# A Perceiver-style block on one core: new orders of score tiles and of the hand-over to self-attention, and GpSimd's subtractions in pieces

**Profiler page.** One profiled execution on the slowest core, in us unless ns is written; L12 is line 12 of the kernel. 1 busy time (PEld: TensorE's weight loads), 2 busy tenths in 40 slices (PEclk: granted clock), 3 DMA queues, 4 the chain that ended last, 5 costly groups with the idle time before them and its releaser, 6 DMA issues.

```text
span 129.4 us, 2289 instructions
## 1 busy us (share of the span) xinstructions
PE 109.2 (84%) x866; PEld 86.0 (66%) x866; DVE 66.0 (51%) x212; ACT 63.7 (49%) x137; POOL 42.8 (33%) x46
## 2 busy tenths in 40 slices
PE   5995899879999999999975849577887797899981
PEld 5964688558999999999965526444566586434540
DVE  0762785526834438234765470499965399220312
ACT  3471999724788896332984011277950210515100
POOL 5029999999999911000000010010000310300000
PEclk9999999999999999999999999999999999999999
DMA  3999999940679700000000599999500000000002
GB/s 124 289 392 422 409 385 401 417 167 0 162 324 468 344 5 0 3 0 5 0 0 0 167 476 415 395 486 435 228 3 0 0 0 0 5 0 0 5 0 81
DMA packets 3754, 22.69 MB, mean 175 GB/s; under 512 B 544, under 2 KB 800, under 8 KB 3360
## 3 DMA queue, kind: packets, MB, share of 16 engines
q1 hardware_dynamic: 3744, 22.55, 43.8%
HBM read 22.29 MB, written 0.26 MB: 174 GB/s over the span
## 4 chain that ended last, share of the span: by engine, by line
PE 54%; DVE 17%; POOL 16%; issue 8%; ACT 2%; POOLq 0%; DVEq 0%
POOL k_lo L365 13%; PE bank L853 6%; PE bank L1075 6%; PE bank L857 6%; PE bank L855 5%; PE bank L841 4%; PE bank L913 3%; DVE biased L514 3%; PE bank L879 3%; PE bank L1090 3%; PE bank L899 3%; PE bank L932 2%; POOL rstd L360 2%; DVE aprobsT L525 2%; PE bank L812 2%
## 5 line engine op out<-in xcount | busy, mean ns | idle before, releaser
L853 PE MATMUL bank<-v_hi,p_hi 128*128 128x258 f32 x64 | 19.6, 306 | 2.4 <-DVE p_lo L464 2.3
L360 POOL TENSOR_TENSOR rstd<-vareps,power 128x1 f32<-128x1 f32 x6 | 3.3, 552 | 53.0 <-DVE vareps L423 53.0
L365 POOL TENSOR_TENSOR k_lo<-k_raw,k_hi 128x1024 fp32r<-128x1024 f32 x7 | 16.8, 2413 | 6.6 <-ACT k_hi L645 6.6
L857 PE MATMUL bank<-v_hi,p_lo 128*128 128x258 f32 x64 | 18.0, 282 | 0.0
L855 PE MATMUL bank<-v_lo,p_hi 128*128 128x256 f32 x64 | 17.9, 280 | 0.0
L370 POOL TENSOR_TENSOR v_lo<-v_raw,v_hi 128x1024 fp32r<-128x1024 f32 x8 | 17.3, 2210 | 0.0
L452 DVE TENSOR_SCALAR_CACHE_REDUCE nS<-bank 128x512 f32<-128x512 f32 x16 | 11.0, 691 | 11.3 <-PE bank L814 10.3
L464 DVE TENSOR_TENSOR p_lo<-bank,p_hi 128x512 fp32r<-128x512 f32 x16 | 11.0, 688 | 9.7 <-ACT p_hi L675 9.6
L718 ACT ACTIVATE aprobs<-biased,nmax 128x128 f32<-128x128 f32 (+1 forms) x32 | 14.1, 443 | 3.2 <-DVE nmax L514 3.2
L668 ACT ACTIVATE nS<-nS,shift,nrstd 128x512 f32<-128x512 f32 x16 | 12.4, 807 | 3.9 <-DVE shift L459 3.9
L853 PEld LDWEIGHTS bank<-v_hi,p_hi 128*128 128x128 f32 x64 | 12.0, 188 | 3.4 <-DVE p_lo L464 3.3
(11 more groups left out here) (126 smaller groups left out, 184.2 us busy)
## 6 DMA issues: line engine op xcount, KB each, us to landing
wup_sb<-w_up SPq DMA_DIRECT2D x2, 4096.0 KB, 17.4
v_raw<-ctx_v SPq DMA_DIRECT2D x8, 512.0 KB, 7.1
wdn_sb<-w_down SPq DMA_DIRECT2D x1, 4096.0 KB, 13.6
k_raw<-ctx_t SPq DMA_DIRECT2D x7, 512.0 KB, 6.3
wqkv_sb<-w_qkv SPq DMA_DIRECT2D x1, 768.0 KB, 7.8
k_raw<-ctx_t SPq DMA_DIRECT2D x2, 256.0 KB, 3.1
x_sb<-x_in SPq DMA_DIRECT2D x1, 256.0 KB, 2.7
wproj_sb<-w_proj SPq DMA_DIRECT2D x1, 256.0 KB, 7.9
```

What stands on the lines that cost most here:

```text
L365: nc.gpsimd.tensor_tensor(k_lo[i % KBUF][:, :, :], k_raw[i % KBUF][:, :, :], k_hi[i % KBUF][:, :, :].bitcast(FP32), ALU.subtract).then_inc ...
L853: nc.tensor.matmul(o_bank[b][:, 0:VC], p_hi[:, n % 2, m], v_hi[:, i, m], start=(i == 0 and m == 0), stop=False)
L857: last = nc.tensor.matmul(o_bank[b][:, 0:VC], p_lo[:, n % 2, m], v_hi[:, i, m], start=False, stop=(i == NCH - 1 and m == NT - 1))
```

**Old kernel.**

| | us |
|---|---|
| three runs | 132.82, 137.50, 137.55 (median 137.50) |
| the profiled execution: time, span | 131.55, 129.4 |
| busy PE, DVE, ACT, POOL | 109.2, 66.0, 63.7, 42.8 |
| granted TensorE clock | 1.00 to 110 us and beyond, 0.97 in the last 10 us |
| score tiles 0 to 15 | 6.7 to 33.9 |
| start to start of matmuls in the score stage | 0.23 |
| start to start of value tiles, 34 to 50 us | 1.87 |
| values of query block 1 done | 71.9 |
| head scores of query block 1 start | 82.25 |

**Reference program.**

```python
x = x + xattn(layernorm(x), ctx)    # softmax(q @ ctx.T) @ ctx: 256 queries, 4096 keys, width 256, fp32
x = x + attn(layernorm(x))          # 16 heads of 16, causal, ALiBi bias, then w_proj
x = x + moe(layernorm(x))           # 8 experts, the top 32 tokens of each, silu-gated
```

**Modification.** The score tiles come in pairs up to chunk 5; of chunks 6 and 7 block 0 comes first. Within a tile the products with `k_hi` go first and those with `k_lo` last. Key chunk 1 is subtracted by VectorE in halves, chunks 2 to 7 by GpSimd in two pieces each and the value chunks in four, and TensorE waits for the piece that it reads. Small constants are made before these subtractions, and one copy of the bias table moves from VectorE to ScalarE. VectorE, ScalarE and TensorE have new orders where the value tiles of block 1 meet the self-attention. The scores are kept with their sign instead of negated, and two warming matmuls at the start go. Hunks that only rename are left out.

```diff
...
 
-TILES = [(i, b) for i in range(5) for b in range(TB)] + [(i, 0) for i in (5, 6, 7)] + [(i, 1) for i in (5, 6, 7)]
+TILES = [(i, b) for i in range(6) for b in range(TB)] + [(6, 0), (7, 0), (6, 1), (7, 1)]
 LAST_TILE = [max(n for n, (_, b) in enumerate(TILES) if b == block) for block in range(TB)]
 
-WARM_BEFORE_NORM_0 = 9
+WARM_BEFORE_NORM_0 = 7
 WARM_BEFORE_NORM_2 = 8
...
                 last = nc.gpsimd.memset(headscale[:, e:e + 1], HD ** -0.5 / SLOPE8[e])
             last.then_inc(const_step, 1)
+            pool.wait_ge(rel_step, 1)
+            nc.gpsimd.affine_select(out=rel[:, 0], in_=rel[:, 0], compare_op=ALU.is_ge, fill=MASKED, base=P,
+                                    pattern=[[-1, 2 * P]], channel_multiplier=1).then_inc(rel_ready, 1)
+            pool.wait_ge(const_step, 2)
+            nc.gpsimd.affine_select(out=headscale[:, :], in_=headscale[:, :], compare_op=ALU.is_ge, fill=0.0, base=0,
+                                    pattern=[[-HD, HPT]], channel_multiplier=1).then_inc(const_step, 1)
             nc.gpsimd.memset(ones_row[:, :], 1.0).then_inc(consts_ready, 1)
             nc.gpsimd.iota(slot_no[:, :], pattern=[[1, CAP]], base=1, channel_multiplier=0,
                            allow_small_or_imprecise_dtypes=True).then_inc(consts_ready, 1)
+            pool.wait_ge(const_step, 3)
+            nc.gpsimd.affine_select(out=headscale[:, :], in_=headscale[:, :], compare_op=ALU.is_ge, fill=0.0,
+                                    base=HD - 1, pattern=[[HD, HPT]],
+                                    channel_multiplier=-1).then_inc(consts_ready, 1)
...
             def rstd_of(n, b):
                 pool.wait_ge(vareps_ready, TB * n + b + 1)
@@ -361,35 +371,22 @@
                                         ALU.pow).then_inc(rstd_ready, 1)
 
             def split_k(i):
-                pool.wait_ge(k_hi_ready, i + 2)
-                nc.gpsimd.tensor_tensor(k_lo[i % KBUF][:, :, :], k_raw[i % KBUF][:, :, :],
-                                        k_hi[i % KBUF][:, :, :].bitcast(FP32), ALU.subtract).then_inc(k_lo_ready, 1)
+                pool.wait_ge(k_hi_ready, i + 3)
+                for k in range(KC):
+                    nc.gpsimd.tensor_tensor(k_lo[i % KBUF][:, k], k_raw[i % KBUF][:, k],
+                                            k_hi[i % KBUF][:, k].bitcast(FP32), ALU.subtract).then_inc(k_lo_ready, 1)
 
             def split_v(i):
                 pool.wait_ge(v_hi_ready, i + 1)
-                nc.gpsimd.tensor_tensor(v_lo[:, i], v_raw[:, i], v_hi[:, i, :, 0:C].bitcast(FP32),
-                                        ALU.subtract).then_inc(v_lo_ready, 1)
-
-            split_k(1)
+                for m in range(NT):
+                    nc.gpsimd.tensor_tensor(v_lo[:, i, m], v_raw[:, i, m], v_hi[:, i, m, 0:C].bitcast(FP32),
+                                            ALU.subtract).then_inc(v_lo_ready, 1)
+
             pool.wait_ge(power_ready, 1)
             for b in range(TB):
                 rstd_of(0, b)
-            split_k(2)
-            split_k(3)
-            pool.wait_ge(rel_step, 1)
-            nc.gpsimd.affine_select(out=rel[:, 0], in_=rel[:, 0], compare_op=ALU.is_ge, fill=MASKED, base=P,
-                                    pattern=[[-1, 2 * P]], channel_multiplier=1).then_inc(rel_ready, 1)
-            split_k(4)
-            pool.wait_ge(const_step, 2)
-            nc.gpsimd.affine_select(out=headscale[:, :], in_=headscale[:, :], compare_op=ALU.is_ge, fill=0.0, base=0,
-                                    pattern=[[-HD, HPT]], channel_multiplier=1).then_inc(const_step, 1)
-            split_k(5)
-            pool.wait_ge(const_step, 3)
-            nc.gpsimd.affine_select(out=headscale[:, :], in_=headscale[:, :], compare_op=ALU.is_ge, fill=0.0,
-                                    base=HD - 1, pattern=[[HD, HPT]],
-                                    channel_multiplier=-1).then_inc(consts_ready, 1)
-            split_k(6)
-            split_k(7)
+            for i in range(2, NCH):
+                split_k(i)
             for i in range(NCH):
...
                 nc.vector.tensor_scalar(xn[:, b], x_sb[:, b], meanvar[:, b, 0:1], None,
...
-                nc.vector.tensor_tensor(k_lo[0][:, k], k_raw[0][:, k], k_hi[0][:, k].bitcast(FP32),
-                                        ALU.subtract).then_inc(k_lo_first, 1)
-                b = k
+            for b in range(TB):
+                variance_of(b)
+
+            def split_k_half(i, k):
+                dve.wait_ge(k_hi_ready, KC * i + k + 1)
+                nc.vector.tensor_tensor(k_lo[i][:, k], k_raw[i][:, k], k_hi[i][:, k].bitcast(FP32),
+                                        ALU.subtract).then_inc(k_lo_halves, 1)
+
+            def queries_lo(b):
                 dve.wait_ge(q_hi_ready, b + 1)
                 cols = slice(b * P, (b + 1) * P)
                 nc.vector.tensor_tensor(q_lo[:, :, cols], ln0_ps[b], q_hi[:, :, cols].bitcast(FP32),
                                         ALU.subtract).then_inc(q_lo_ready, 1)
-            for b in range(TB):
-                variance_of(b)
+
+            split_k_half(0, 0)
+            queries_lo(0)
+            split_k_half(0, 1)
+            queries_lo(1)
 
             def keep_scores(n):
                 i, b = TILES[n]
                 dve.wait_ge(scores_in_psum, n + 1)
-                nc.vector.tensor_scalar(nS[b][:, i], s_bank[n % 4][:, :], -1.0, None, ALU.mult, ALU.min,
-                                        accum_out=negmax[:, b, i:i + 1]).then_inc(scores_kept, 1)
...
 
             def shift_of(b):
 
                 dve.wait_ge(scores_kept, LAST_TILE[b] + 1)
-                step(nc.vector.tensor_reduce(rowneg[:, b:b + 1], negmax[:, b], AX.X, ALU.min))
-                nc.vector.tensor_scalar(shift[:, b:b + 1], rowneg[:, b:b + 1], rstd[:, b:b + 1], None,
-                                        ALU.mult).then_inc(shift_ready, 1)
+                step(nc.vector.tensor_reduce(rowmax[:, b:b + 1], tilemax[:, b], AX.X, ALU.max))
+                nc.vector.tensor_scalar(shift[:, b:b + 1], rowmax[:, b:b + 1], rstd[:, b:b + 1], -1.0,
+                                        ALU.mult, ALU.mult).then_inc(shift_ready, 1)
 
             def lo_of(n):
                 dve.wait_ge(p_hi_ready, n + 1)
@@ -465,23 +469,15 @@
                                         p_hi[:, n % 2].rearrange("p n q -> p (n q)").bitcast(FP32),
                                         ALU.subtract).then_inc(p_lo_ready, 1)
 
...
-            for n in range(4, 8):
-                keep_scores(n)
-            keep_scores(8)
-            dve.wait_ge(rel_ready, 1)
-            nc.vector.tensor_scalar(rel[:, 1], rel[:, 0], 1.0 / 16, None, ALU.mult)
-            keep_scores(9)
-            for n in range(10, 13):
+            keep_scores(0)
+            split_k_half(1, 0)
+            split_k_half(1, 1)
+            for n in range(1, LAST_TILE[0] + 1):
                 keep_scores(n)
             shift_of(0)
-            keep_scores(13)
-            keep_scores(14)
+            keep_scores(LAST_TILE[0] + 1)
             lo_of(0)
-            keep_scores(15)
+            keep_scores(LAST_TILE[1])
             shift_of(1)
             dve.wait_ge(consts_ready, 3)
             step(nc.vector.tensor_reduce(q_scale[:, :], headscale[:, :].rearrange("p (r u) -> p u r", u=2), AX.X,
@@ -551,27 +547,28 @@
             lo_of(9)
             norm_apply(1, 0, xn1_ready)
             lo_of(10)
+            lo_of(11)
             odd_queries(0)
-            lo_of(11)
             lo_of(12)
+            dve.wait_ge(rel16_ready, 1)
             bias_unit(0, 0)
+            lo_of(13)
             bias_unit(0, 1)
-            lo_of(13)
+            lo_of(14)
             bias_unit(0, 2)
+            lo_of(15)
+            bias_unit(0, 3)
             copy_transposed(0, 0, aprobsT0_ready)
-            lo_of(14)
-            bias_unit(0, 3)
+            add_attention(1)
             copy_transposed(0, 1, aprobsT0_ready)
-            lo_of(15)
+            norm_apply(1, 1, xn1_ready)
             spread_sums(0, 0)
             copy_transposed(0, 2, aprobsT0_ready)
-            add_attention(1)
+            odd_queries(1)
             copy_transposed(0, 3, aprobsT0_ready)
-            norm_apply(1, 1, xn1_ready)
             spread_sums(1, 0)
             normalize_y(0, 0)
             normalize_y(1, 0)
-            odd_queries(1)
 
...
@@ -648,14 +645,25 @@
                 scalar.wait_ge(v_loaded[i], 16)
                 nc.scalar.activation(v_hi[:, i, :, 0:C], v_raw[:, i], ACT.Copy).then_inc(v_hi_ready, 1)
 
-            for k in range(KC):
+            def first_half(k):
                 scalar.wait_ge(k_first_loaded[k], 16)
                 nc.scalar.activation(k_hi[0][:, k], k_raw[0][:, k], ACT.Copy).then_inc(k_hi_ready, 1)
-            for b in range(TB):
+
+            def queries_hi(b):
                 scalar.wait_ge(qT_in_psum, b + 1)
```

(137 more changed lines are left out.)

1 line of the change is left out of this document (removed).

**Effect.** Change in run time: -5.7%.

Four runs after took 125.87, 125.99, 124.85 and 126.70 us, median 125.93; four runs of before 137.50, 137.55, 132.82 and 134.21, median 135.86. The ratio is 0.943, with a 95% interval of 0.928 to 0.957: faster by 5.7%. The profiled executions, both with a granted clock of 1.00, took 131.55 us (span 129.4) before and 125.87 us (span 124.1) after. (The 0.97 noted above for the last 10 us of before is not a fall: from 119 us to the end of the span, at 129.4, the granted clock is 1.00.)

What follows compares the result with a forecast made beforehand. Score stage held by GpSimd's key subtractions, value stage by TensorE, hand-over by TensorE's waits: minus 2.5, plus 0.5, minus 4.5 make minus 6.5 us on 131.6, about 125; likely 126.5 us unprofiled, range 123 to 131.5.

Steps and rivals of the forecast that it cites:

- its three terms: Whole kernel: score stage minus 2.5 us, value stage plus 0.5 us, hand-over to self-attention minus 4.5 us; sum minus 6.5 us.
- The 1.5 us put on top: Whole time: from about 125 us to a likely 126.5 us, as unprofiled runs of before lie at 132.8 to 137.5.
- Last score tile at 31.3 us, minus 2.5 us: Score stage: with the new tile order the last score tile is done at about 31.3 us instead of 33.9.
- The third score tile: Score stage: with key chunk 1 on VectorE, tile 2 can start near 9.5 us instead of 11.3.
- Value pieces cost 0.5 us: Value stage: GpSimd, at some 0.1 us of start cost a piece, just keeps up with TensorE; 0.5 us taken back.
- the 3 us that GpSimd was said to have in hand: Value stage: GpSimd's 17.3 us of value chunks had about 3 us of slack against TensorE's 1.87 us a tile.
- Of TensorE's four waits at the hand-over, 0.94, 1.38, 2.27 and 1.65 us, together 6.2, count 4.5: Hand-over to self-attention: new orders save 4.5 of 6.2 us of waits for `p_lo` (twice), `xn` and `qM`; some becomes other waits.
- Queries ahead of keys: Hand-over: forming queries before keys, against the 1.65 us wait for `qM`; counted within the 4.5 us, no size of its own.
- If each piece costs 0.5 us, the time is 136 to 141 us: GpSimd: 24 extra value and 6 key pieces add 15 us, values end some 10 us later; slower by over 2%: 0.03.

**Why the prediction was right.**

The forecast was 126.5 us, in 123 to 131.5, faster with 0.91; measured were 125.93 us. The main cause of the outcome is the new order of work where the value tiles of the second query block meet the self-attention: with that alone in the kernel before, the time fell from 133.17 to 127.11 us, and with everything else of the change but that, it was 133.95 us, no difference. The mechanism of that part was forecast. That the whole sum, about 125 us for a profiled execution, came so near to the 125.87 us measured is partly luck: its three terms were off by 1.4, 1.2 and 1.5 us, the first two one way and the third the other. The 1.5 us put on top, since other runs of before were longer than the profiled one, were not needed: no run of the changed kernel was above 126.70 us.

- "Last score tile at 31.3 us, minus 2.5 us": it came at 32.8, minus 1.1. GpSimd can start on key chunk 3 only when ScalarE has rounded it, as was said; but that waits for value chunk 0, which landed at 13.42 us and not at 12.82, and five chunks in ten pieces took 12.6 us instead of 12, so GpSimd had the keys done at 28.06 us, not 27. Left out of the sum was a wait that the new tile order makes: TensorE stood 0.68 us before the first transposes, for ScalarE's exponentials. The third score tile, forecast for about 9.5 us, started at 10.38, behind a wait of 1.33 us for the second half of key chunk 0, which landed 2 us later than before.
- "Value pieces cost 0.5 us": they cost 1.7. The price per piece was near: the estimate was 0.10 us; 32 pieces take 20.68 us and 8 whole chunks 17.32 us, so the 24 extra ones cost 0.14 us each. The step that failed is what was held against it: the 3 us that GpSimd was said to have in hand. GpSimd had started at 27.4 us and TensorE on the values at 33.9; in the changed kernel TensorE starts 1.1 us earlier and GpSimd 0.6 us later, which takes 1.7 of the 3 us before a piece is counted. A chunk every 2.59 us against a tile every 1.87 us then uses up the rest by chunk 5. With whole value chunks TensorE kept 1.87 us a tile, and with whole key chunks too the runs at a clock of 1.00 were 1.9 us shorter in the mean than those of the changed kernel.
- "Of TensorE's four waits at the hand-over, 0.94, 1.38, 2.27 and 1.65 us, together 6.2, count 4.5": the stage became 5.8 to 6.0 us shorter. All four are gone from its timeline and new ones of 0.87 and 0.43 us came, which is 4.9 us; the other 1 us lies in shorter gaps that I have not taken apart.
- Queries ahead of keys: forecast as part of that sum, and worth its whole wait. With the keys put back ahead of the queries, and nothing else changed, the wait of 1.65 us was back and the time was 129.75 us; at equal clock (0.987) that is 2.1 us more.
- "If each piece costs 0.5 us, the time is 136 to 141 us" did not come, at 0.14 us each.

The prediction did not see that the time of before goes with a second thing, TensorE's clock. In 20 runs of before the mean granted clock was between 0.925 and 1.00, and the times between 131.4 and 138.9 us; four runs at 1.00 took 131.4 to 132.3. In 16 runs of the four kernels that have the new hand-over whole, the clock was never below 0.986. With only half of the waits taken away (VectorE's subtractions for the last probability tiles moved ahead, the other orders of the hand-over old) it was down to 0.911, and with only the wait for the queries put back, down to 0.935. That these waits let the clock fall is inferred from this, and from two traces in which it falls in or just behind them. At a clock of 1.00 the change is worth 6.4 us (means of four runs of before, 131.74, and two after, 125.36 us), of which the hand-over's orders alone bring 5.8 (one run, 125.98); the difference between the medians, 9.9 us, holds that and some of the falls of the clock.

**What to carry to other kernels.**

Where one engine finishes the work of one stage and three engines take up the next, write down for each of them what stands in its queue ahead of the instruction that the next stage waits for: here copies that nobody needed for microseconds stood ahead of 0.7 us subtractions, and reordering them, with the queries ahead of the keys, was worth 5.8 us, more than all changes to tiles. Cutting an engine's instruction into pieces costs a start for each further piece (0.14 us here, on GpSimd); set that against the slack as it will be after the other parts of the change, not as it is in the old trace. And judge the removal of TensorE's waits by several runs with their clocks: half of the removal may bring nothing in the median while all of it brings more than its waits.

**What the runs showed of the hardware that I had not expected.**

**The clock after a wait.** In the kernel of before with only VectorE's subtractions for the last probability tiles moved ahead, TensorE ran at full clock to 72 us, was busy 0.19 us of the two before, and then had the 1.2 GHz level to about 79 us; 1 us behind its next wait, of 1.65 us, it had that level again, from 82.3 to 95.6 us, although it was busy nearly all of that time. With everything of the change but the hand-over the fall came 1 us after the end of the same wait, near 77.6 us, and ended near 81. Yet the trace of before has the same wait of 2.27 us and a clock of 1.00. So the same waits cost little but their length in one run and up to 6 us more in another (136.02 against 129.76 us for the first of these kernels). The Trainium skill, "TensorE: Matmul & The Clock Gate", section "What's actually happening", says that a monitor of how busy the engine has been lately sets the clock to one of two levels, and that work releases the throttle; the two levels agree with these windows, while 13 us at the lower one with TensorE busy is not explained by it. What held it down is open. Another such fall lay near the end, in the changed kernel with all of GpSimd's chunks whole: the up-projections, 48 matmuls, took

```profile
...
104.66 7.05 PE L1093 MATMUL bank<-wup_sb,xg_T 128*32 128x512 f32 x48 [0.64 <-DVE xg_T L624]
...
```

where the changed kernel took 5.36 us for them at a clock of 1.00. The traces of two more kernels have it at the same place (6.95 us with the hand-over's orders alone, 7.05 with the keys ahead of the queries), and the other five, of before and of the changed kernel among them, don't (5.36 us each). TensorE's wait just ahead is 0.64 or 0.65 us in all of these. It costs up to 1.7 us, and nothing here shows that the change bears on it.

**GpSimd's price for a piece.** The same 8,192 elements a partition of the value chunks took 17.32 us in 8 instructions and 20.68 us in 32. For keys, 11.86 us in 5 and 12.58 us in 10, again 0.14 us each.

**VectorE held up by GpSimd.** VectorE's subtraction of a half key chunk, both inputs in SBUF, took 0.69 us alone and 1.78 us when GpSimd's had begun 0.05 us before; GpSimd's next piece, begun while that one ran, in turn took 1.73 us instead of 1.28; in the kernel before, a VectorE multiplication of two elements a partition took 2.37 us during one of GpSimd's 2.41 us subtractions. VectorE's subtractions with one input in PSUM kept 0.69 us beside GpSimd's all through the value stage. The Trainium skill, "SBUF — State Buffer", section "Who interferes with whom", says that a VectorE instruction with two SBUF inputs contends with a GpSimd instruction that reads SBUF, because its second input comes through the read interface that the two share. Of VectorE's modes that use both its ports it says that whoever issues first has the shared ports for the whole instruction. The traces agree with the first, and the half key chunk was held as the second describes it: VectorE's ended 0.55 us behind the end of GpSimd's. This makes key chunk 1 on VectorE a matter of luck: it was ahead of GpSimd by 0.9 us in the changed kernel's trace and by 0.9 to 1.1 us in three others, and behind it, at a cost of 1.1 us to TensorE, in that with whole value chunks. There VectorE was late since the first score matmuls started 0.43 instead of 0.23 us apart, while the granted clock was recorded as 1.00; the reason for that is open.
